# Three slots for the attention weights, down units spread anew, a bank copy moved ahead of a tanh, and another order in the first pair

## The edit

1. Attention weights turn through three slots. In even blocks from the third on, the halves q0 q1 k0 k1 v0 v1 o0 o1 lie in slots 0 1 2 0 1 2 0 1, in odd ones in 2 0 1 2 0 1 0 1; SyncE issues each load one projection earlier.
2. `FILL` has a fifth place, behind the output projection, and one list for each attention block instead of each 512-position block; the second `fill(START)` at a pair's start is gone.
3. In a gate and up stage ScalarE copies the bank ahead of the second tanh, not behind it.
4. First pair: another order of casts, stores and the first loads; `v` weights get a place of their own; 12 raw halves ahead of the first attention and 2 behind each projection half of the second block; the next pair's x is loaded once into four buffers, not twice into two, and normalised in two groups of four; the first down weights go to a slot of their own.

```diff
-        if _g == 1 or _g % 2 == 0:
+        if _g == 1:
             _s = _at % 2
         else:
-            _s = 2 if _at == 0 else (_at + 1) % 2
+            _s = ((2, 0, 1, 2, 0, 1, 0, 1) if _g % 2 else (0, 1, 2, 0, 1, 2, 0, 1))[_at]
...
-            _s = (0, 1, 6, 7)[_d % 4]
+            _s = 8 if _d == 0 else (0, 1, 6, 7)[_d % 4]
...
-RAW_FILL = (2, 2, 2, 1)
-RAW_MID = 6
-FILL = ((3, 3, 3, 1), (4, 4, 3, 1))
+RAW_FIRST, RAW_PROJ, RAW_MID = 12, 2, 4
+RAW_FILL = (2, 2, 1, 1, 1)
+FILL = ((3, 3, 2, 2, 1), (3, 3, 3, 2, 1), (3, 3, 3, 2, 1), (3, 3, 3, 2, 0))
 START = 4
...
+            if kind == "v":
+                return SBS[:, 4096 * eh:4096 * eh + 4096].bitcast(F16)
...
# TensorE, attend(): behind the output projection
+                fill(amount[4])
# TensorE, start of a pair
                     xn_transpose(sp, range(4, 8))
-                    fill(START)
...
                             project(kind, g, eh)
+                            if g == 1:
+                                fill(RAW_PROJ)
                     if g == 0:
                         xn_transpose(0, range(4, 8))
+                        fill(RAW_FIRST)
                     for qb in range(TCN):
-                        attend(g, qb, fill, RAW_FILL if sp == 0 else FILL[u])
+                        attend(g, qb, fill, RAW_FILL if sp == 0 else FILL[qb])
...
# ScalarE, stage()
                     a.activation(THB, CB[0], AF.Tanh, scale=HALF_GS).then_inc(th_done, 1)
-                    a.wait_ge(d_done, n)
-                    a.wait_ge(gt_done, f + 1)
-                    a.activation(THB, DB, AF.Tanh, scale=HALF_GS).then_inc(th_done, 1)
                 if i < NGRP:
...
                     a.copy(bank(4 * (i % 2) + 3), bank(4 * (i % 2) + 2)).then_inc(wc_done, 1)
+                if i > 0 and kind == 0:
+                    a.wait_ge(d_done, n)
+                    a.wait_ge(gt_done, f + 1)
+                    a.activation(THB, DB, AF.Tanh, scale=HALF_GS).then_inc(th_done, 1)
...
# SyncE, even blocks of the later pairs
+                load_wa("k", g, 0)
+                projected("q", g, 0)
+                load_wa("k", g, 1)
+                for tc in range(TCN - 1):
+                    transpose_q(g, tc)
+                projected("q", g, 1)
+                load_wa("v", g, 0)
+                transpose_q(g, TCN - 1)
+                projected("k", g, 0)
+                load_wa("v", g, 1)
...
# GpSimd, the next pair's x in the first pair
+            def load_x1(ats):
+                for at in ats:
+                    u, tc = divmod(FIRST_ORDER[at], 4)
+                    if at >= 4:
+                        gp.wait_ge(ln_ap, 8 + at - 3)
+                    gp.dma_start(X4[at % 4], x_rows(2 + u, tc)).then_inc(x1_ld[at % 4], 16)
```

More of the change, by code:

```diff
@@ L118 @@
 WD_N = {}
-_c = [0] * 8
+_c = [0] * 9
 _l = [0] * 8
@@ L130 @@
             WD_N[_p, _d] = (_s, _l[_s])
[L132 to L134 removed]
+RAW_FIRST, RAW_PROJ, RAW_MID = 12, 2, 4
+RAW_FILL = (2, 2, 1, 1, 1)
+FILL = ((3, 3, 2, 2, 1), (3, 3, 3, 2, 1), (3, 3, 3, 2, 1), (3, 3, 3, 2, 0))
 START = 4
[L136 removed]
+RAW_STAT, RAW_ROOT, RAW_AP = (61, 76), (66, 82), (67, 86)
+FIRST_ORDER = (4, 5, 6, 7, 0, 1, 2, 3)
 LN_STAGE, ROOT_STAGE, AP_STAGE = 5, 14, 16
@@ L232, in build_nc @@
         XL = (XE[:, 0:1024], XE[:, 1024:2048])
+        X4 = (XL[0], XL[1], DB, HID[:, 22528:24576].bitcast(F32))
         def lno(c):
@@ L257, in wd_slot @@
             return (WD[:, 0:2048], WD[:, 2048:4096], WA[0][:, 0:2048], WA[0][:, 2048:4096],
-                    WA[1][:, 0:2048], WA[1][:, 2048:4096], WS0[:, 0:2048], XS[:, 4096:6144])[s]
+                    WA[1][:, 0:2048], WA[1][:, 2048:4096], WS0[:, 0:2048], XS[:, 4096:6144],
+                    QF[:, 0:2048].bitcast(F16))[s]
         def hid_at(hc, u, tc):
@@ L286, in build_nc @@
         x0_ld = [mk(f"x0_ld{i}") for i in range(8)]
+        x1_ld = [mk(f"x1_ld{i}") for i in range(4)]
         xl_ld = [mk(f"xl_ld{i}") for i in range(2)]
@@ L296, in build_nc @@
         wd_ld = [mk(f"wd_ld{i}") for i in range(6)]
-        wd_cast = {s: mk(f"wd_cast{s}") for s in (0, 1, 6, 7)}
-        wd_st = {s: mk(f"wd_st{s}") for s in (0, 1, 6, 7)}
+        wd_cast = {s: mk(f"wd_cast{s}") for s in (0, 1, 6, 7, 8)}
+        wd_st = {s: mk(f"wd_st{s}") for s in (0, 1, 6, 7, 8)}
         qt_ld = [mk(f"qt_ld{i}") for i in range(4)]
@@ L335, in xn_transpose @@
                     b = c % 4
-                    t.wait_ge(ln_ap, 8 * sp + c + 1)
+                    t.wait_ge(ln_ap, 8 * sp + (FIRST_ORDER.index(c) if sp == 1 else c) + 1)
                     take(b)
@@ L583, in first_roots, with second_root, second_apply @@
                                  bias=CST[:, 0:1]).then_inc(ln_rt, 1)
+            def second_root(half):
+                c = FIRST_ORDER[4 * half]
+                a.wait_ge(mv_done, 8 + 4 * half + 4)
+                a.activation(st(RSTD0 + c, 4), STAT[:, MV0 + 2 * c:MV0 + 2 * c + 8].rearrange(
+                                 "p (t u) -> p t u", u=2)[:, :, 1], AF.Sqrt, bias=CST[:, 0:1]
+                             ).then_inc(ln_rt, 1)
+            def second_apply(at):
+                c = FIRST_ORDER[at]
+                a.wait_ge(ln_nm, at // 4 + 1)
+                if c < 4:
+                    a.wait_ge(at_done, 8)
+                a.activation(lno(c), X4[at % 4], AF.Identity, bias=st(NMR0 + c), scale=st(RSTD0 + c)
+                             ).then_inc(ln_ap, 1)
             def ln_root(sp):
@@ L590, in ln_apply @@
             def ln_apply(sp, c):
-                a.wait_ge(ln_nm, sp)
-                a.wait_ge(xl_ld[c % 2], 16 * (8 * (sp - 1) + 4 + c // 2 + 1))
+                a.wait_ge(ln_nm, sp + 1)
+                a.wait_ge(xl_ld[c % 2], 16 * (8 * (sp - 2) + 4 + c // 2 + 1))
                 if c < 4:
                     a.wait_ge(at_done, 8 * sp)
-                elif sp > 1:
+                else:
                     a.wait_ge(sg_done, 16 * (sp - 1))
@@ L611, in xn_evict, with norms @@
                            ).then_inc(xn_ev, 1)
-            def norms(kind, g):
+            def norms(kind, g, fill):
                 for at in range(9):
@@ L631, in norms, with v_evict @@
                         a.activation(st(8 + r, 8), st(r, 8), AF.Sqrt).then_inc(rt_done, 1)
-            def v_evict(g):
+                    if g == 1 and at in (4, 8):
+                        fill(RAW_PROJ)
+            def v_evict(g, fill):
                 for eh in range(2):
@@ L651, in raw_half @@
                     a.activation(THR, bank(4, 2), AF.Tanh, scale=HALF_G).then_inc(th_done, 1)
[L652 to L656, removed]
+                for half in range(2):
+                    if n == RAW_ROOT[half]:
+                        second_root(half)
+                    if RAW_AP[half] <= n < RAW_AP[half] + 4:
+                        second_apply(4 * half + n - RAW_AP[half])
             def down_unit(sp, ps, j, tc):
@@ L686, in attend @@
                     a.wait_ge(wo_done, 2 * a_n + half + 1)
+                    if a_n in (0, 4):
+                        a.wait_ge(wa_st["v", a_n // 4], 16)
                     if a_n == 8:
@@ L750, in act_program @@
                     xn_evict(sp, range(4, 8))
-                    fill(START)
                 for u in range(2):
                     g = 2 * sp + u
-                    norms("q", g)
-                    norms("k", g)
+                    norms("q", g, fill)
+                    norms("k", g, fill)
                     if g == 0:
                         first_roots(range(4, 8))
-                    v_evict(g)
+                    v_evict(g, fill)
                     if g == 0:
                         xn_evict(0, range(4, 8))
+                        fill(RAW_FIRST)
                     for qb in range(TCN):
-                        attend(g, qb, fill, RAW_FILL if sp == 0 else FILL[u])
+                        attend(g, qb, fill, RAW_FILL if sp == 0 else FILL[qb])
                     if g == 0:
@@ L793, in first_ln, with second_stat, second_scale @@
                                         ALU.subtract, ALU.mult).then_inc(ln_ap, 1)
+            def second_stat(at):
+                c = FIRST_ORDER[at]
+                v.wait_ge(x1_ld[at % 4], 16 * (at // 4 + 1))
+                for hf in range(2):
+                    v.bn_stats(st(BN0 + 12 * c + 6 * hf, 6),
+                               X4[at % 4][:, 512 * hf:512 * hf + 512]).then_inc(bn_done, 1)
+                v.wait_ge(bn_done, 16 + 2 * at + 2)
+                v.bn_aggr(st(MV0 + 2 * c, 2), st(BN0 + 12 * c, 12)).then_inc(mv_done, 1)
+            def second_scale(half):
+                c = FIRST_ORDER[4 * half]
+                v.wait_ge(ln_rt, 9 + half)
+                v.reciprocal(st(RSTD0 + c, 4), st(RSTD0 + c, 4)).then_inc(ln_rc, 1)
+                v.wait_ge(ln_rc, 9 + half)
+                v.scalar_tensor_tensor(st(NMR0 + c, 4), STAT[:, MV0 + 2 * c:MV0 + 2 * c + 8].rearrange(
```

(189 more changed lines are left out.)

79 lines of the change are left out of this document (removed).

## The program it belongs to

```python
def reference(x, Wq, Wk, Wv, Wo, w_gate, w_up, w_down):  # x [32, 2048, 1024]
    xn = (x - mean(x)) / sqrt(var(x) + 1e-5)
    # attention: 16 heads of 64, each position sees a window of 128
    q, k, v = l2norm(heads(xn @ Wq.T)), l2norm(heads(xn @ Wk.T)), heads(xn @ Wv.T)
    p = softmax(q @ k.T + alibi_and_window_mask)
    s = (p @ v) @ Wo.T
    # feed-forward, integer weights scaled by 1/127, hidden width 3072
    h = silu(xn @ w_gate.T) * (xn @ w_up.T)
    g = silu(h @ w_down.T)
    return x + s * g
```

## Where the time went without the edit

| | us |
|---|---|
| median of 3 runs (3479.92 to 3490.18) | 3489.14 |
| profiled execution, slowest core | 3491.53 |
| its span in the profile | 3490.0 |
| spans of the 8 cores | 3456.8 to 3490.0 |
| PE busy | 3051.4 (87%) |
| DVE busy / ACT busy / POOL busy | 1746.2 / 1437.4 / 555.0 |
| PE busy from 0 to 485 us (about the first pair) | 333.24, granted clock 0.89 |
| PE busy from 785 to 920 us (gate and up groups) | 128.47, granted clock 1.00 |
| PE busy from 1320 to 1445 us (projections and attention) | 108.24, granted clock 0.95 |
| PE's wait for the first down weights of all (WD<-wd) | 15.8 |

### One profiled run, no edit

One profiled execution on the slowest core, in us unless ns is written; L12 is line 12 of the kernel. 1 busy time (PEld: TensorE's weight loads), 2 busy tenths in 40 slices (PEclk: granted clock), 3 DMA queues, 4 the chain that ended last, 5 costly groups with the idle time before them and its releaser, 6 DMA issues.

```text
span 3490.0 us, 55525 instructions; the slowest of 8 cores (3456.8 to 3490.0 us)
## 1 busy us (share of the span) xinstructions
PE 3051.4 (87%) x17632; PEld 1405.7 (40%) x17632; DVE 1746.2 (50%) x2668; ACT 1437.4 (41%) x2333; POOL 555.0 (16%) x696
## 2 busy tenths in 40 slices
PE   4689668899888998889988999889988899888997
PEld 2344234444444444444433444444444344344443
DVE  4355433457443663437543476345753457444661
ACT  2334134345443464334633455334544345443441
POOL 0000102120031200221011300113002120031106
PEclk9899789999999999999999999999999999999999
DMA  9875776666555654556455555465554566455635
GB/s 176 174 192 127 196 181 170 186 207 208 149 158 152 226 183 139 159 156 247 151 155 170 176 204 165 132 180 198 204 157 152 153 214 213 133 153 152 207 124 175
DMA packets 257285, 606.62 MB, mean 174 GB/s; under 512 B 150768, under 2 KB 150768, under 8 KB 239600
## 3 DMA queue, kind: packets, MB, share of 16 engines
q1 hardware_dynamic: 210608, 449.95, 41.7%
q0 software_dynamic: 46400, 153.12, 16.4%
HBM read 526.45 MB, written 70.25 MB: 171 GB/s over the span
## 4 chain that ended last, share of the span: by engine, by line
PE 57%; DMA 12%; issue 10%; ACT 9%; DVE 8%; SPq 3%; POOL 1%; DVEq 0%; ACTq 0%; POOLq 0%
PE psB L397 14%; PE psA L410 9%; PE psB L410 9%; PE psA L358 9%; PE psA L524 7%; PE psB L377 4%; DMA WA<-wkT_s 3%; DMA WA<-wvT_s 3%; SPq L1071 2%; PE psA L475 2%; ACT AOF L683 2%; DVE SQ L974 2%; DMA WD<-wdT_s 1%; PE psA L494 1%; DMA XE<-x 1%
## 5 line engine op out<-in xcount | busy, mean ns | idle before, releaser
L358 PE MATMUL psA<-WA,XN 128*128 128x512 f16 x2784 | 668.3, 404 | 138.4 <-DMA WA<-wkT_s 62.7
L397 PE MATMUL psB<-WD,HID 128*128 128x512 f16 x2720 | 630.0, 380 | 23.9 <-DMA WD<-wd 15.8
L924 DVE TENSOR_TENSOR PT<-PT,EB 128x512 bf16<-128x512 bf16 x496 | 248.2, 515 | 760.5 <-ACT PT L677 743.1
L358 PEld LDWEIGHTS psA<-WA,XN 128*128 128x128 f16 x2784 | 282.4, 103 | 522.4 <-issue 239.2
L1257 POOL TENSOR_TENSOR GB<-GB,SBS 128x512 f32<-128x512 f32 x128 | 148.9, 1163 | 1503.8 <-DVE GB L893 1502.3
L397 PEld LDWEIGHTS psB<-WD,HID 128*128 128x128 f16 x2720 | 250.8, 98 | 308.9 <-issue 33.5
L677 ACT ACTIVATE PT<-psA 128x512 bf16<-128x512 f32 x496 | 256.1, 602 | 122.1 <-PE psA L475 121.9
L821 DVE TENSOR_REDUCE STAT<-SQ 128x8 f32<-128x512 f32 x256 | 174.9, 684 | 258.1 <-ACT SQ L624 250.6
L624 ACT ACTIVATE SQ<-psA 128x512 f32<-128x512 f32 x256 | 152.6, 596 | 345.0 <-PE psA L358 323.8
L524 PE MATMUL psA<-WA,AOF 128*128 128x512 bf16 x1024 | 231.3, 379 | 34.0 <-ACT AOF L683 33.6
L718 ACT ACTIVATE KV<-SQ 128x1024 f32<-128x1024 f32 x84 | 88.8, 1057 | 243.2 <-DVE SQ L974 243.2
(11 more groups left out here) (144 smaller groups left out, 4515.4 us busy)
## 6 DMA issues: line engine op xcount, KB each, us to landing
WD<-wdT_s SPq DMA_DIRECT2D x164, 512.0 KB, 4.4
XE<-x POOLq DMA_DIRECT2D x112, 512.0 KB, 5.8
WS<-guT_s SPq DMA_DIRECT2D x56, 896.0 KB, 6.2
QF<-guT_s SPq DMA_DIRECT2D x56, 896.0 KB, 5.2
KV<-guT_s SPq DMA_DIRECT2D x56, 896.0 KB, 5.3
XE<-x POOLq DMA_DIRECT2D x128, 256.0 KB, 4.6
out<-XE POOLq DMA_DIRECT2D x128, 256.0 KB, 3.8
WA<-wkT_s SPq DMA_DIRECT2D x30, 1024.0 KB, 6.7
```

The costliest lines, as they stand in the source:

```text
L358: i = t.matmul(bank(tc), XN[u][:, 512 * dc + 128 * tc:512 * dc + 128 * tc + 128], w[:, 512 * dc:512 * dc + 512], start=(dc == 0), stop=(dc ...
L397: i = t.matmul(bank(4 + tc), hid_at(hc, u, tc), w[:, 512 * k:512 * k + 512], start=(hc == 0), stop=(hc == HCN - 1))
L924: v.tensor_tensor(PT[:, o:o + 512], PT[:, o:o + 512], EB[:, o:o + 512], ALU.mult).then_inc(em_done, 1)
```

## Timing with the edit

The kernel now needs 7.6% less time.

| | before | changed |
|---|---|---|
| median of all executions | 3484.53 us (4) | 3223.73 us (4) |
| lowest | 3476.88 us | 3212.33 us |
| ratio | 1 | 0.9242, 95% interval 0.9206 to 0.9278 |
| span of the profiled execution, slowest core | 3490.0 us (core 7) | 3223.9 us (core 0) |
| PE busy | 3051.4 us (87%) | 2995.2 us (93%) |

The change takes 264 us off (0.0758 of 3484.53). Of the 266 us between the two spans, 210 us are idle time of PE and 56 us are busy time, although PE does the same work.

A forecast was written before the change was run, and what follows sets the result against it. PE was taken to bound every later pair, the weight stream the first. Savings of 109 + 55 + 52 + 20 + 45 = 281 us, less 35, left 245: 3489 - 245 = 3244 us, 8 times in 10 within 3190 to 3330.

The forecast's parts named there:

- slow matmuls behind these waits: Projections behind the 28 waits for k and v weights: about 2 us back for each wait, 55 us, beside the 109 us.
- Down units: Attention: moved units cover waits of 37.4 us for scores and most of 33.6 for AOF; new gaps 15; net 52 us.
- Bank copy: Gate and up stages: the copy no longer stands behind a tanh waiting for VectorE, saving 20 of 26.8 us.
- First pair: First pair, PE busy 333 of 485 us: raw halves forward, x loaded once, early down weights; weight stream stays limit; 45 us.
- way to a slower kernel: First pair: early raw halves wait for the raw weight ring, about 90 us; ends near 3510 us; chance of slower 0.03.
- the allowance of 35 us: Whole kernel: gaps in the norm chain and other waits that come up afterwards take back 35 of 281 us.
- The four terms: Savings summed to 281 us: slots with slow matmuls (109 + 55), down units 52, bank copy 20, first pair 45.

## Afterwards

### Why the prediction was right

The kernel went from 3484.5 to 3223.7 us, ratio 0.9242 (0.9206 to 0.9278). The prediction was 3244 us, with a range of 3190 to 3330.

**The main cause** is that the attention weights turn through three slots and are asked for a projection earlier. With this part alone the kernel before took 3332.6 us, ratio 0.9538, 161 us off (149 to 173). With this part alone undone the changed kernel's ratio rose from 0.9242 to 0.9689, which is 156 us (130 to 182). That is some 60% of the 264 us. Each of 28 projection halves used to wait about 4 us for its weights, 109 us in all.

**A wait cost more than its length.** The prediction put 55 us on slow matmuls behind these waits, read off one wait. With the three slots alone in the kernel before, the projection matmuls from the second pair on were busy 586 us instead of 639 (means of the eight cores), 53 us less, beside 107 us less idle time. The kernel before shows it in place: the granted clock was 1.00 in the 14 us before such a wait and 0.55 in the 6.6 us behind it. The rule on the clock gate in "TensorE: Matmul & The Clock Gate" of the Trainium skill (Why this matters for your kernels), that a long enough gap between bursts of matmuls takes the clock down, fits both.

**Down units.** The prediction expected nearly all of 71 us of waits to go, 15 to come back, and 52 us net. With the down units alone spread anew in the kernel before, 44 us came off (30 to 57): the 71 us went, 18.6 came back at the masked scores, the exponentials and the attention output, and 9.9 more in waits for the weights of the gate and up groups, which the prediction did not have.

**Bank copy.** ScalarE copies a bank before a tanh instead of behind it. 20 us were expected; alone it gave 26 us (18 to 34), of which the waits explain 15 and shorter busy time most of the rest.

**First pair.** The prediction took 45 us. The second pair started 62 us earlier as a mean of the eight cores (407.3 for 469.4 us; 30 to 85 by core), and 62 us earlier on the slowest core of each profile (485.4 to 423.4). Here a size was off, and so was the picture of the place. The waits of PE in the first pair of the changed kernel, up to 447 us:

```profile
PE psB L385 <- DVE HID L927: 38.6, 3, 37.9
PE psA L348 <- DVE TM L826: 15.2, 3, 12.1
PE psB L385 <- DMA WS<-gu: 14.5, 1, 14.5
PE psA L513 <- DVE TM L996: 9.8, 7, 2.6
PE psA L366 <- ACT VH L668: 4.9, 1, 4.9
```

The waits for HID, which the kernel before had late in the pair, did not shrink from 42.3 us as a sum; they moved. Late in the pair, from 295 us on, only 4.1 us are left of them. Now one wait of 37.9 us stands in front of the first attention block: the twelve raw halves placed there need HID, which still holds the k weights until they are stored. The chain of waits of the changed kernel names what that wait stood on (start us, us, what), with the next one for a raw weight buffer behind it:

```profile
97.96 14.42 SPq L1134
...
113.09 9.37 DMA wkT_s<-HID
...
122.63 1.23 DVE HID L927
...
133.22 7.36 DMA guT_s<-WS
...
141.62 22.17 DMA WS<-gu
```

SyncE issued the four transposes (L1134) in order ahead of the store. What made up for both is at the ends of the pair: the first transposes waited 15.2 us for their input instead of 39.6 for the identity matrix behind four loads, the 18.9 us for the first transposed keys and the 17.6 us for the v weights are gone or under 1 us, and the first down weights cost 0.8 us instead of 15.8. The prediction's way to a slower kernel was that raw halves, placed early, wait in PE's order for the ring of raw weights, four to five times at some 20 us. That came true once, at 14.5 us; the 37.9 us stand on the store of the k weights, which the prediction did not have. The pair gained all the same.

**The step that missed** is the allowance of 35 us, taken off the sum of the parts for "gaps in the norm chain and in other waits". The norms took nothing back: the projections of the changed kernel waited 0.9 us in all for VectorE's norms. From the second pair on the whole change saved 18 us less than its parts alone (204 for 222 us, means of the eight cores). About half of that was one wait at the start of the second pair, 7.2 us as a mean with slower matmuls behind it, which the prediction did not foresee. Its chain on core 0:

```profile
417.62 4.58 DMA guT_s<-WD
422.24 0.48 issue
422.73 0.49 POOL WD L1325
...
423.25 10.85 DMA WS<-wd
...
434.16 0.32 SPq L1151
...
434.64 12.26 DMA XS<-wkT_s
...
447.24 3.15 PE psA L366 x7
```

SyncE's list has the stores of the second and third piece of down weights ahead of the load of the k weights. They wait for GpSimd's casting loads, 11.3 us for the second (WD<-wd) and 4.0 more for the third (WS<-wd, 10.85 us long). What the load itself has to wait for was done by 417 us: the last store out of its slot had landed at 408 us, and VectorE's last gate ended at 417.0. The load was issued at 434.6 and then took 12.26 us. The free slot was there; the order of one queue kept it from being used. No run moved the load ahead of the stores, so what that would give is not shown.

**How the number came out.** The four terms were 164, 52, 20 and 45 us, 281 in all; measured as means of the eight cores they are 159, 39, 24 and 62, 284 in all. The down units were put 13 us too high and the first pair 17 us too low, and that these cancel is luck. What is left between the forecast and the measured gain, 245 and 264 us, is the allowance. (281 less 35 is 246; the 1 us changes nothing.)

What stays open: the changed first pair was not run alone. Its 62 us rest on the start of the second pair, which lies at 453 to 485 us on every core of the four kernels with the old first pair and at 386 to 423 us with the new one; how they divide among its edits is not shown. The third slot and the earlier loads were only tried together. And half of the 18 us that the parts lose in company has no known place.

### What to carry to other kernels

Price a wait of the matmul engine by the matmuls behind it too: here 4 us of idle time came with nearly 2 us of slower work, so 28 such waits were worth 161 us and not 109. Short waits were worth only their length: behind waits of 0.55 and 0.65 us for AOF the 16 matmuls took 3.61 us, as they do without a wait. When a load is late though its buffer could be free, count the uses between the release of a slot and the next need, and read the issuing queue's own order: a third slot removed all 28 waits, and the one that came up new was a store in front of the load.

### What the runs showed of the hardware

The granted clock fell in waits of 3.35 and 3.62 us, in a program whose PE is busy 87% of the time: it was 1.00 up to the first wait, 0.79 in the last 2.2 us of it, 0.50 (1.2 GHz) for the 12 matmuls of the first 4.8 us behind it, and 1.00 again after some 17 matmuls. With the 28 waits gone the granted clock after 485 us was 1.00 instead of 0.98 over 2848 us.

A weight load of 1 MB that took 6 us in a later pair of the kernel before took 12.26 us at the start of the second pair of the changed kernel, where the DMA share of the stretch from 400 to 480 us was 0.85 at 224 GB/s; from 447 us on it was 0.60 at 187 GB/s. At that place of this kernel a load needs twice the lead.
